# Four input products of a selective scan moved from VectorE to GpSimd, and TensorE's readout sums placed one state later

## The edit

For the states 7, 9, 11 and 13 TensorE's selection and VectorE's product are left out. ScalarE copies the rows of B and C from PSUM to SBUF in float32 (`xf`), a DMA writes them to HBM (`rows_b`), and one DMA for each of the four states reads the 4 rows of that state back, spread over 128 partitions (`bs`, two buffers). GpSimd multiplies them by dt*u (`bu`) three states ahead of the scan, between its readouts. The decays of these states go to the PSUM bank that their selection used, and the scan reads them there. The sum of readout n is issued one state later in TensorE's order, behind the selections for the states to come, and `hc` has four buffers where it had three; `y_back` moves along by one state, behind C's last selection. The first layernorm's and the second's semaphores are merged and `hp` lies in `rot`, to make room.

```diff
-        HC_RING, CS_RING = 3, 3
+        HC_RING, CS_RING = 4, 3
+        BY_POOL, LEAD = (7, 9, 11, 13), 3
...
+        xf = sb2("xf", [2 * 32, T])
+        bs = sb2("bs", [P, 2, T])
+        bu = sb2("bu", [P, 2, T])
...
-        hp = sb2("hp", [P, H // 2, W])
+        hp = rot[:, :].rearrange("p (r w) -> p r w", w=W)
...
+        def by_dve(n):
+
+            return n + 1 - sum(g <= n for g in BY_POOL)
...
             transposed(du, True)
-            y_sum(eng, 0)
             for n in range(1, NS):
-                if 3 < n + 2 < NS:
+                if 3 < n + 2 < NS and n + 2 not in BY_POOL:
                     b_select(eng, n + 2)
                 if n + 1 < NS:
                     c_select(eng, n + 1)
-                if n == IN_T:
+                if n == IN_T + 1:
                     y_back(eng)
-                if n == NS - 2:
+                if n == NS - 1:
                     eng.wait_ge(pre_ready, 1)
                     eng.wait_ge(scan_done, NS - 1)
                     pre_pe(eng, 0)
-                y_sum(eng, n)
+                y_sum(eng, n - 1)
+            y_sum(eng, NS - 1)
...
         def decay(eng, n):

+            if n in BY_POOL:
+                eng.wait_ge(scan_done, n - 1)
+                S.activation(banks(b_bank(n)), dt[:, :], ACT.Exp, scale=An[:, n:n + 1]).then_inc(da_done, 1)
+                return
...
             eng.wait_ge(xd_ps, HALVES)
+            S.activation(xf[:, :], PS[0:2 * 32, 2:4, :].rearrange("p k n -> p (k n)"), ACT.Copy).then_inc(xf_ready, 1)
             S.activation(xhi[:, :], banks(2), ACT.Copy).then_inc(hi_ready, 1)
...
-                if n + 3 < NS:
+                if n + 2 in BY_POOL:
+                    decay(eng, n + 2)
+                if n + 3 < NS and n + 3 not in BY_POOL:
                     decay(eng, n + 3)
...
         def scan(eng, n):

             eng.wait_ge(da_done, n + 1)
-            eng.wait_ge(bu_done, n + 1)
+            if n in BY_POOL:
+                j = BY_POOL.index(n)
+                eng.wait_ge(bu_pool, j + 1)
+                decays, inputs = banks(b_bank(n)), bu[:, j % 2, :]
+            else:
+                eng.wait_ge(bu_done, by_dve(n))
+                decays, inputs = da[:, n % RING, :], banks(b_bank(n))
             if n >= RING:
                 eng.wait_ge(hc_done, n - RING + 1)
-            V.tensor_tensor_scan(hS[:, n % RING, :], da[:, n % RING, :], banks(b_bank(n)), 0.0,
-                                 ALU.mult, ALU.add).then_inc(scan_done, 1)
+            V.tensor_tensor_scan(hS[:, n % RING, :], decays, inputs, 0.0, ALU.mult, ALU.add).then_inc(scan_done, 1)
+
+        def pool_product(eng, j):
+
+            eng.wait_ge(bs_in[j % 2], 16 * (j // 2 + 1))
+            if j >= 2:
+                eng.wait_ge(scan_done, BY_POOL[j - 2] + 1)
+            G.tensor_tensor(bu[:, j % 2, :], dtu[:, :], bs[:, j % 2, :], ALU.mult).then_inc(bu_pool, 1)
...
             for n in range(1, NS):
-                products(eng, n)
+                if n not in BY_POOL:
+                    products(eng, n)
                 scan(eng, n)
...
+            eng.wait_ge(dtu_ready, HALVES)
             for n in range(NS - 1):
+                if n + LEAD in BY_POOL:
+                    pool_product(eng, BY_POOL.index(n + LEAD))
                 read_out(eng, n)
...
+            def spread_b(j):
+
+                n = BY_POOL[j]
+                if j >= 2:
+                    eng.wait_ge(bu_pool, j - 1)
+                row = rows_b.rearrange("(k q n) t -> k q n t", k=2, n=N8)[n // N8, :, n % N8, :]
+                eng.dma_start(bs[:, j % 2, :], row.unsqueeze(1).broadcast_to([Q, DI, T])).then_inc(bs_in[j % 2], 16)
             for p, ready in enumerate((hi_ready, mid_ready, xlo_ready)):
+                if p == 1:
+                    eng.wait_ge(xf_ready, 1)
+                    eng.dma_start(rows_b, xf[:, :]).then_inc(xf_out, 16)
                 eng.wait_ge(ready, 1)
...
+            eng.wait_ge(xf_out, 16)
+            for j in range(len(BY_POOL)):
+                spread_b(j)
```

More of the change, by code:

```diff
@@ L195, in program @@
 def program(nc, inp, out):
+    rows_b = nc.dram_tensor("rows_b", (64, T), F32, kind="Internal").ap()
     ctx = ExitStack()
@@ L1353, in program @@
         xp = sb2("xp", [P, H // 2, WP])
-        hp = sb2("hp", [P, H // 2, W])
+        hp = rot[:, :].rearrange("p (r w) -> p r w", w=W)
         rope_ready = sem("rope_ready")
         xo_ready = sem("xo_ready")
[L1358 to L1361, removed]
+        lc_ps = sem("lc_ps")
+        lsq_ready = sem("lsq_ready")
+        lv_ps = sem("lv_ps")
+        lr_ready = sem("lr_ready")
         lo_ready = sem("lo_ready")
@@ L1386, in program @@
         cs_ready = sem("cs_ready")
+        xf_ready = sem("xf_ready")
+        xf_out = sem("xf_out")
+        bs_in = [sem(f"bs_in{i}") for i in range(2)]
+        bu_pool = sem("bu_pool")
         bu_done = sem("bu_done")
@@ L1398, in program @@
         mix_ready = sem("mix_ready")
-        rot_ready = sem("rot_ready")
-        wpjc_ps = sem("wpjc_ps")
         pjb_ps = sem("pjb_ps")
@@ L1430, in norm0_pe @@
             eng.wait_ge(xg_ready[2], 1)
-            E.matmul(PS[:, BK_CEN[0], 0:PAD + SIDE], K["centre"], xgo[:, LATE:], start=True, stop=True).then_inc(lc_ps[0], 1)
+            E.matmul(PS[:, BK_CEN[0], 0:PAD + SIDE], K["centre"], xgo[:, LATE:], start=True, stop=True).then_inc(lc_ps, 1)
             eng.wait_ge(xg_ready[2], 2)
@@ L1436, in norm0_pe @@
             E.matmul(PS[:, BK_CEN[1], PAD:SIDE], K["centre"], xgo[:, 0:LATE], start=True, stop=True,
-                     skip_group_check=True).then_inc(lc_ps[0], 1)
+                     skip_group_check=True).then_inc(lc_ps, 1)
             eng.wait_ge(wpjc_ready, 1)
             for s in range(2):
-                eng.wait_ge(lsq_ready[0], s + 1)
+                eng.wait_ge(lsq_ready, s + 1)
                 n = IN_CP[s].stop - IN_CP[s].start
-                E.matmul(PS[:, BK_VAR[s], 0:n], K["chavg"], csq[:, IN_CP[s]], start=True, stop=True).then_inc(lv_ps[0], 1)
+                E.matmul(PS[:, BK_VAR[s], 0:n], K["chavg"], csq[:, IN_CP[s]], start=True, stop=True).then_inc(lv_ps, 1)
         def norm0_act(eng):
             for s in range(2):
-                eng.wait_ge(lc_ps[0], s + 1)
+                eng.wait_ge(lc_ps, s + 1)
                 n = IN_CP[s].stop - IN_CP[s].start
-                S.activation(csq[:, IN_CP[s]], PS[:, BK_CEN[s], 0:n], ACT.Square).then_inc(lsq_ready[0], 1)
+                S.activation(csq[:, IN_CP[s]], PS[:, BK_CEN[s], 0:n], ACT.Square).then_inc(lsq_ready, 1)
             for s in range(2):
-                eng.wait_ge(lv_ps[0], s + 1)
+                eng.wait_ge(lv_ps, s + 1)
                 n = IN_CP[s].stop - IN_CP[s].start
                 act_link(eng, S.activation(crs[:, IN_CP[s]], PS[:, BK_VAR[s], 0:n], ACT.Ln, bias=K["eps"]))
-                S.activation(crs[:, IN_CP[s]], crs[:, IN_CP[s]], ACT.Exp, scale=-0.5).then_inc(lr_ready[0], 1)
+                S.activation(crs[:, IN_CP[s]], crs[:, IN_CP[s]], ACT.Exp, scale=-0.5).then_inc(lr_ready, 1)
         def taken_off(part, ready):
@@ L1464, in norm1_act @@
             for s in range(2):
-                eng.wait_ge(lc_ps[1], s + 1)
-                S.activation(lsq[:, 1, COLS[s]], PS[:, BK_LC[s], 0:SPAN // 2], ACT.Square).then_inc(lsq_ready[1], 1)
+                eng.wait_ge(lc_ps, HALVES + s + 1)
+                S.activation(lsq[:, 1, COLS[s]], PS[:, BK_LC[s], 0:SPAN // 2], ACT.Square).then_inc(lsq_ready, 1)
             for s in range(2):
-                eng.wait_ge(lv_ps[1], s + 1)
+                eng.wait_ge(lv_ps, HALVES + s + 1)
                 act_link(eng, S.activation(lrs[:, 1, COLS[s]], PS[:, BK_LV[s], 0:SPAN // 2], ACT.Ln, bias=K["eps"]))
-                S.activation(lrs[:, 1, COLS[s]], lrs[:, 1, COLS[s]], ACT.Exp, scale=-0.5).then_inc(lr_ready[1], 1)
+                S.activation(lrs[:, 1, COLS[s]], lrs[:, 1, COLS[s]], ACT.Exp, scale=-0.5).then_inc(lr_ready, 1)
         def pre_pe(eng, s):
@@ L1486, in b_select @@
                 eng.wait_ge(scan_done, n - 1)
-            if n >= B_DIRECT and (n % N8 == 0 or n == B_DIRECT):
+            if n == B_DIRECT or n == N8:
                 eng.wait_ge(stacked[B_STACK + n // N8], 16 * PARTS)
@@ L1549, in l2_pe @@
             E.matmul(PS[:, 6, 0:1], wpj0[:, :, :], nb[:, :], start=True, stop=True).then_inc(pjb_ps, 1)
-            E.matmul(PS[:, 5, 0:P], K["centre"], wpj[:, :, :], start=True, stop=True).then_inc(wpjc_ps, 1)
+            E.matmul(PS[:, 5, 0:P], K["centre"], wpj[:, :, :], start=True, stop=True).then_inc(pjb_ps, 1)
             keep_warm(7, BK_Y)
@@ L1616, in l2_pe @@
             for s in range(2):
-                eng.wait_ge(rot_ready, s + 1)
-                shaped(K["centre"], BK_LC, rot, s, True).then_inc(lc_ps[1], 1)
+                eng.wait_ge(mix_ready, 2 + s + 1)
+                shaped(K["centre"], BK_LC, rot, s, True).then_inc(lc_ps, 1)
             for s in range(2):
```

(14 more changed lines are left out.)

## The program it belongs to

```python
dt = softplus(dt_raw + dt_proj_b)            # 128 x 1024 on a core
Bm = x_dbl[..., 1:17]; Cm = x_dbl[..., 17:]  # 16 rows each, shared by the 32 channels of a group
A = -exp(A_log)
def step(h, inp):
    dt_t, B_t, C_t, u_t = inp
    dA = exp(dt_t[:, :, None] * A)
    h = dA * h + dt_t[:, :, None] * B_t[:, None, :] * u_t[:, :, None]
    y = einsum('bdn,bn->bd', h, C_t)
    return (h, y)
y = ys + D * u
y = y * silu(z)                              # then out-projection, rotation, norm, projection
```

## Where the time went without the edit

| | |
|---|---|
| time, median of 3 runs | 199.42 us (198.59 to 199.55) |
| the profiled execution's own time | 197.51 us |
| its span on the slowest core | 195.7 us |
| VectorE scan, line 1706 | 16 x 2286 ns |
| VectorE product, line 1698 | 16 x 1208 ns, no idle time before them |
| GpSimd readout, line 1716 | 17 in all, the last two states as halves; 23.0 us idle before them |
| TensorE selection of C, line 1507 | 379 ns a matmul, two to a selection |
| ScalarE decay, line 1631, and copy of C, line 1638 | 1142 ns and 1024 ns |

### Its profile

One profiled execution on the slowest core, in us unless ns is written; L12 is line 12 of the kernel. 1 busy time (PEld: TensorE's weight loads), 2 busy tenths in 40 slices (PEclk: granted clock), 3 DMA queues, 4 the chain that ended last, 5 costly groups with the idle time before them and its releaser, 6 DMA issues. The chain is left out here.

```text
span 195.7 us, 2885 instructions; the slowest of 8 cores (193.5 to 195.7 us)
## 1 busy us (share of the span) xinstructions
PE 163.9 (84%) x1085; PEld 78.6 (40%) x1089; DVE 149.4 (76%) x234; ACT 101.6 (52%) x165; POOL 88.1 (45%) x59
## 2 busy tenths in 40 slices
PE   0889996999999979989999979867465576999992
PEld 0255542222122114676366432643242334437480
DVE  0578299699999999957633699999999999953700
ACT  2003877689844163342056898875755746604110
POOL 2000019999999209602005604776757667500000
PEclk9999999999999999999999999999999999999998
DMA  5992001710555000000120024000000000000002
GB/s 154 251 313 92 0 0 27 164 30 0 111 107 107 3 0 0 3 0 2 11 100 0 0 51 98 17 0 0 0 0 0 0 3 2 0 0 0 0 0 57
DMA packets 2894, 8.33 MB, mean 43 GB/s; under 512 B 512, under 2 KB 1024, under 8 KB 2560
## 3 DMA queue, kind: packets, MB, share of 16 engines
q1 hardware_dynamic: 2720, 8.01, 16.3%
q10 hardware_dynamic: 160, 0.13, 0.3%
HBM read 4.47 MB, written 0.26 MB: 24 GB/s over the span
## 5 line engine op out<-in xcount | busy, mean ns | idle before, releaser
L1716 POOL TENSOR_TENSOR hc<-hS,cs 128x1024 f32<-128x1024 f32 (+1 forms) x17 | 35.6, 2097 | 23.0 <-ACT cs L1638 10.5
L696 POOL TENSOR_TENSOR ue<-eT,vT 128x1024 f32<-128x1024 f32 x16 | 31.1, 1984 | 27.0 <-DVE ue L986 27.0
L1706 DVE TENSOR_TENSOR_SCAN hS<-da,PS 128x1024 f32<-128x1024 f32 x16 | 36.6, 2286 | 1.5
L889 PE MATMUL PS<-ue,taps 128*32 128x512 f32 x256 | 30.8, 598 | 3.2 <-issue 3.2
L1513 PE MATMUL PS<-cst,hc 128*128 128x128 f32 x104 | 14.2, 278 | 15.5 <-POOL hc L1716 15.5
L1638 ACT ACTIVATE cs<-PS 128x1024 f32<-128x1024 f32 x15 | 15.4, 1024 | 14.4 <-PE PS L1507 14.4
L958 DVE TENSOR_TENSOR on<-PS,rdT 128x1024 f32<-128x1024 f32 x16 | 19.4, 1215 | 2.6 <-issue 1.3
L968 DVE STREAM_TRANSPOSE oTs<-on 128x1024 f32<-128x1024 f32 x16 | 19.9, 1245 | 0.5
L1513 PEld LDWEIGHTS PS<-cst,hc 128*128 128x128 f32 x104 | 11.2, 140 | 21.4 <-POOL hc L1716 21.4
L1698 DVE TENSOR_TENSOR PS<-dtu,PS 128x1024 f32<-128x1024 f32 x16 | 19.3, 1208 | 0.0
L1631 ACT ACTIVATE da<-dt,An 128x1024 f32<-128x1024 f32 x16 | 18.3, 1142 | 0.0
(11 more groups left out here) (315 smaller groups left out, 278.0 us busy)
## 6 DMA issues: line engine op xcount, KB each, us to landing
ue<-ue SPq DMA_DIRECT2D x5, 512.0 KB, 4.2
x<-in_x SPq DMA_DIRECT2D x4, 512.0 KB, 7.6
cst<-in_consts SPq DMA_DIRECT2D x1, 512.0 KB, 10.8
rope<-in_rope SPq DMA_DIRECT2D x1, 512.0 KB, 4.3
pb<-in_pack_b SPq DMA_DIRECT2D x1, 414.0 KB, 10.3
sel<-in_select SPq DMA_DIRECT2D x1, 288.0 KB, 11.0
taps<-in_band SPq DMA_DIRECT2D x1, 256.0 KB, 9.4
stack<-xhi SPq DMA_DIRECT2D x4, 64.0 KB, 2.0
```

The costliest lines, as they stand in the source:

```text
L696: G.tensor_tensor(*weighted(s, hh), ALU.mult).then_inc(u_pool, 1)
L889: ins = E.matmul(PS[32 * c:32 * c + 32, bank + r, :], taps[:, hh * HH + c, r, :], ue[:, at:at + 2, hh * HH + c, :], start=True, stop=True, ...
L1706: V.tensor_tensor_scan(hS[:, n % RING, :], da[:, n % RING, :], banks(b_bank(n)), 0.0, ALU.mult, ALU.add).then_inc(scan_done, 1)
L1716: G.tensor_tensor(hc[:, n % HC_RING, a], hS[:, n % RING, a], cs[:, n % CS_RING, a], ALU.mult).then_inc(hc_done, 1)
```

## A guess before measuring

The prediction took GpSimd to set the pace after the change, in place of VectorE. Its terms, -1.0 us at readout 12 and +0.6 us behind it, were summed to about -0.3 us, giving 199.1 us, range 197.3 to 200.6.

## On the chip

The kernel now needs 1.3% more time.

The kernel became slower: 201.54 us in the median (201.09 to 202.15) against 199.07 us, a ratio of 1.0126 with an interval of 1.0085 to 1.0167. The profiled execution took 202.15 us, its slowest core 200.0 us.

The account below looks back on a forecast made before the run.

Parts of the forecast that it names:

- forecast of no difference: Whole kernel: same time as before had a chance of 0.57, faster 0.27, slower 0.16.
- GpSimd takes over as the pacemaker: Scan loop: four added products fill GpSimd's idle time; ten readouts and four products take 2.31 to 2.36 us each.
- The copy of B's rows on ScalarE moves readout 3 by 0.1 to 0.2 us: Loop start: the copy pushes the first decays by about 1 us, scan 0 and readout 3 by 0.1 to 0.2 us.
- Readout 12 ends 0.6 to 1.4 us earlier than before: Loop end: readout 12 ends at 161.5 to 162.3 us, before at 162.88; gains 0.6 to 1.4 of 4.8 us.
- 10.8 us from readout 12 to the product with z: Behind the loop: 3.17 us to C's last copy, then 7.6 us of TensorE's queue to the product; before 10.17 us.
- All of TensorE's durations as in the profile before: Behind the loop, unstated: sums about 1.75 us, projection pairs 0.87, y's way back 0.86, last selection about 0.4.
- The forecast's own sum: Whole kernel: -1.0 us at readout 12 and +0.6 us behind it, given as about -0.3 us.
- the forecast's slower case of 201.2 us: Loop: GpSimd's items take 2.5 us, from VectorE's denser traffic or late rows of B; readout 12 ends near 164.2 us.

## Review

### Why the forecast of no difference was wrong

The change made the kernel 1.26% slower, and the main cause is the order of TensorE's work behind the loop: turning y back stands behind C's last selection, which waits for ScalarE's last copy of C. TensorE pauses for 2.03 us and then has everything still to do, and on three of eight cores its clock falls to half in that pause. With only these two steps exchanged the kernel took 1.0007 of the kernel before (0.9967 to 1.0046), in the profiled execution 199.94 us against 202.15. The way from the last copy of C to the product with z went from 9.30 us in the mean (8.68 to 10.38) to 7.81 us on every core; it was 8.02 us before the change. In the four kernels with C's last selection first the clock fell there on 13 of 32 cores, in the three with y first on none of 24. The longer way is 1.28 us of the 1.71 us by which the stretch from the scan's first product to the product with z grew; the other 0.43 us are in the loop, where a gain was forecast.

The forecast, 199.1 us (197.3 to 200.6), point by point:

- *GpSimd takes over as the pacemaker, 2.31 to 2.36 us for each readout and product.* Right. From its first to its fourth product nine pieces take 20.81 us on the slowest core, 2.31 us each, without a pause. The Trainium skill, "GPSIMD Engine Reference", section "3.1 Elementwise — side-by-side cycle accounting", has an addition of two float32 tensors take 1.96 times as long on GpSimd as on VectorE; the trace of these multiplications agrees, 2.36 us against 1.21 us.
- *The copy of B's rows on ScalarE moves readout 3 by 0.1 to 0.2 us.* This step failed. The copy takes 1.00 us on ScalarE, and the write of the rows stands in SyncE's queue ahead of eight of the twelve loads of `stack`, the tile out of which TensorE selects rows; the first load that TensorE's selection of C waits for is issued 6.0 us behind the scan's first product, where it was 4.4 us. That selection starts at 8.73 us instead of 6.65 us, and readout 3 ends 0.83 us later in the mean (17.49 against 16.66 us).
- *Readout 12 ends 0.6 to 1.4 us earlier than before.* Wrong: 0.11 us later in the mean (48.25 against 48.14 us), within the forecast on one core alone. Besides the late start, the rows of B that take their way through HBM landed late: GpSimd waited for them on four of eight cores, 0.23 to 2.37 us, 0.66 us in the mean over all. I had named late rows as the way to 201.2 us but given them no place in the sum. With those two buffers filled ahead of the loop the last copy of C came at 50.30 us instead of 50.72 us behind the scan's first product.
- *10.8 us from readout 12 to the product with z, where it was 10.17 us.* Right at full clock: on core 5, readout 12 ends 49.99 us behind the first product and the product with z starts at 60.77 us. So the new order's price at full clock, some 0.6 us, was in the forecast. The mean over the cores is 11.78 us. On the three cores with the clock down behind the loop it is 12.47 to 12.96 us; on three others 11.30 to 12.09 us, since TensorE, at half clock shortly before, starts the sum of state 12 late.
- *All of TensorE's durations as in the profile before.* This step failed too, and it stood in no sentence of its own: every term of the tail was a duration at full clock. The changed kernel gives TensorE four selections less and longer waits for GpSimd, and the granted clock, 1.00 throughout the loop before, went to 0.50 and back on all eight cores. A sum of 1.09 us then takes 1.92 us, and VectorE waits for selections of B (1.27 us ahead of its product for state 14 on the slowest core). The sum of state 12 starts 0.05 us behind its readout on four cores and 0.62 to 1.40 us behind it on the others, 0.40 us more in the mean.

The forecast's own sum was -0.3 us (its terms, -1.0 + 0.6, give -0.4); the stretch moved by +1.71 us. Readout 12 came some 1.1 us later than the middle of its forecast, by the late start and the late rows, and the tail took 1.0 us longer, 0.62 us by the half clock behind the loop and 0.40 us by the late sum of state 12. That the measured time lies near the forecast's slower case of 201.2 us is in part luck: late rows did come, but that case had readout 12 some 1.3 us later than before, and it came 0.11 us later.

The sum as the runs give it, in us behind the first product. The best cores of any run, at 56.98 us, 1.34 us earlier than before, are five of a kernel that turns y back first, fills the two buffers ahead of the loop and lets TensorE add products with zeros while it waits. Against this stand, in the changed kernel, 0.87 us for the order behind the loop at full clock (8.68 - 7.81), 0.62 us for half clock there (9.30 - 8.68), 0.66 us for late rows and 0.70 us for later first readouts (17.49 - 16.79). The 0.20 us left are what the rest of the loop loses: -1.34 + 0.87 + 0.62 + 0.66 + 0.70 + 0.20 = 1.71, and 1.71 us were measured (60.02 - 58.31). These 0.20 us are not the whole price of half clock in the loop, since the products with zeros take time too. Nor is the step from 58.06 to 57.60 us, when the products with zeros were added to the other two edits: there the first four readouts ended 0.88 us earlier, for another reason. The kernel's time moved by 2.5 us, more than the mean: the slowest core decides, and the cores now spread from 58.96 to 60.77 us where all took 58.31 us.

Moving the sums one state later, without the moved products, had a ratio of 1.0186 (1.0125 to 1.0247). There the sums' new place, with y's way back behind C's last selection, costs 3.30 us of the stretch: the sum of state 12 starts at 50.09 us instead of 48.19 us, behind a selection that waits for a scan, and the way takes 9.52 us. The moved products with the sums left in their old place were not run, nor was the write of the rows put behind the loads of `stack`; what either gives stays open.

### What to carry to other kernels

Before work is taken from TensorE or its waits are made longer, ask what its clock will do: here the durations read from a profile at full clock did not hold (1.92 us for 1.09). A copy and a DMA put ahead of a loop delay what queues behind them: here readout 3 by 0.83 us, where 0.1 to 0.2 us were forecast. When a loop's order is moved by one step, read the drain behind it as a chain of its own, and put work whose input is there (y's way back) ahead of work that waits (the last selection). And a relief of the busiest engine is worth only the slack of the next: here four products of 1.21 us, 4.8 us, gave 1.34 us on the best cores of any run.

### What the runs showed of the hardware

TensorE's clock fell from 2.4 to 1.2 GHz, on some cores without any long standstill. On core 7 its multiplications paused 1.55 us at most between their first selection out of `stack` and the first fall. On core 0 they paused 2.35 us ahead of 141.23 us, and by windows of 2 us the clock was then:

```profile
139.00:141.00 2.00, 0.00 (x0) 0.00 (x0) 1.91 (x3) 1.41 (x2) 2.00 (x1) 1.00 0.30 88
142.00:144.00 2.00, 1.57 (x7) 0.62 (x6) 2.00 (x2) 0.69 (x1) 2.00 (x2) 0.50 0.26 76
144.00:146.00 2.00, 2.00 (x9) 1.53 (x8) 2.00 (x2) 0.96 (x2) 2.00 (x2) 0.50 0.25 76
```

It stayed at 0.50 while TensorE was busy all the time from 144 to 146 us, and came back later. The Trainium skill, "TensorE: Matmul & The Clock Gate", section "What's actually happening", says that "the default state is throttled, and activity releases the throttle"; the trace agrees, with products of zeros holding 1.00 through the loop on four of eight cores of one kernel and five of another, where without them all eight fell. Pauses of 1.44 us a state, as the kernel before had them, never lowered it in the loop, nor did 1.59 us a state with the sums one state later alone.

The DMA that spreads a row of B moves 512 KB, but in these windows only a quarter of the DMA engines' time is used and about 100 GB/s are moved, where the loads at the start reach a share of about 1.0 and 231 to 296 GB/s (columns as above):

```profile
130.00:135.00 5.00, 4.28 (x27) 2.32 (x25) 4.81 (x4) 4.65 (x5) 5.00 (x3) 1.00 0.26 94
135.00:140.00 5.00, 2.52 (x14) 1.36 (x14) 4.91 (x4) 1.44 (x2) 4.28 (x3) 1.00 0.26 104
```

It fits that two of them, issued from 127.07 us on, kept GpSimd waiting until 136.50 us. The Trainium skill, "DMA: Bandwidth & Descriptors", section "Why a DMA increments its semaphore by 16 and not by 1", says that the number of engines is the largest, up to 16, that divides the sizes of the slowest dimensions on both sides. With 4 rows as the slowest dimension of the source that is 4 of 16 engines, and the share of 0.26 agrees; a transfer cut in another way was not tried.

A packet of instructions seems to hold up a small transfer. The 64 KB load that TensorE's first selection out of `stack` waits for is issued 6.0 us behind the scan's first product in the changed kernel and in every variant that moves the products. In four of these kernels an 8 KB packet of instructions starts on a DMA queue at 7.2 to 7.7 us, and the load lands 2.45 to 3.72 us after its issue (32 cores); where the packet itself took longest, 1.87 us, so did the load. In the two kernels with products with zeros no such packet stands there, and it lands after 2.00 to 2.03 us (16 cores). In the kernel before, a packet starts at 4.7 to 5.0 us, within 0.7 us of the load's issue, and the load still lands after 1.98 to 2.07 us. That the later packet is the reason is read from this agreement; no run moved it alone.
